# Inverse lengths of q and k by tile of 128 positions instead of by pair, and steps of two halves as two steps

**Profile.** One profiled execution on the slowest core, in us unless ns is written; L12 is line 12 of the kernel. 1 busy time (PEld: TensorE's weight loads), 2 busy tenths in 40 slices (PEclk: granted clock), 3 DMA queues, 4 the chain that ended last, 5 costly groups with the idle time before them and its releaser, 6 DMA issues.

```text
span 957.5 us, 19956 instructions
## 1 busy us (share of the span) xinstructions
PE 778.8 (81%) x7439; PEld 566.8 (59%) x7439; DVE 665.8 (70%) x1575; ACT 660.0 (69%) x1545; POOL 544.8 (57%) x326
## 2 busy tenths in 40 slices
PE   5977888778788888878879779878978888878884
PEld 5855656555565755555566665556666566556652
DVE  4667775868777866676786877576677766686732
ACT  2355758777776857868775866877676877768682
POOL 3176741858675544585766643393967762675700
PEclk9888999999999999999989989999899999999997
DMA  7000000000000000000000000000000000000000
GB/s 214 1 11 13 1 2 1 2 1 2 1 1 24 2 1 12 13 1 1 1 2 1 23 1 12 12 1 1 2 1 1 12 2 12 2 1 1 1 1 22
DMA packets 12710, 10.02 MB, mean 10 GB/s; under 512 B 1088, under 2 KB 11720, under 8 KB 12616
## 3 DMA queue, kind: packets, MB, share of 16 engines
q1 hardware_dynamic: 12616, 8.77, 3.0%
HBM read 6.67 MB, written 2.10 MB: 9 GB/s over the span
## 4 chain that ended last, share of the span: by engine, by line
PE 34%; DVE 22%; ACT 18%; issue 12%; POOL 12%; DMA 0%; POOLq 0%; SPq 0%; ACTq 0%; DVEq 0%
ACT probs L1040 6%; PE pair L737 6%; POOL roots L1561 5%; PE dense L894 4%; DVE qk L1285 3%; POOL qk L1609 3%; DVE space L1486 3%; PE mixed L783 3%; PE dense L975 2%; DVE neg_max L1307 2%; DVE q_norm L1491 2%; PE dense L858 2%; PE mixed L848 2%; PE dense L859 2%; PE dense L860 2%
## 5 line engine op out<-in xcount | busy, mean ns | idle before, releaser
L1609 POOL TENSOR_TENSOR qk<-space 128x512 f32<-128x512 f32 x128 | 178.8, 1402 | 26.1 <-DVE q_norm L1491 23.0
L1561 POOL TENSOR_TENSOR roots<-powers,minus_half 128x32 f32<-128x32 f32 (+1 forms) x33 | 174.8, 5296 | 17.0 <-DVE powers L1499 16.1
L1040 ACT ACTIVATE probs<-pair,neg_max 128x128 f32<-128x128 f32 x512 | 139.1, 397 | 11.3 <-DVE neg_max L1307 10.7
L975 PE MATMUL dense<-wq_hi,h_hi 128*128 128x512 f32 x192 | 93.6, 488 | 50.1 <-DVE space L1486 24.1
L1606 POOL TENSOR_TENSOR space<-space,tables 128x512 f32<-128x512 f32 x64 | 86.9, 1358 | 58.4 <-ACT space L1167 58.4
L1486 DVE TENSOR_TENSOR space<-dense,tables 128x512 f32<-128x512 f32 x128 | 87.5, 683 | 44.0 <-ACT space L1167 43.7
L1307 DVE TENSOR_REDUCE neg_max<-pair 128x4 f32<-128x512 f32 x128 | 81.3, 682 | 31.5 <-PE pair L822 31.4
L1163 ACT ACTIVATE squares<-dense 128x512 f32<-128x512 f32 x128 | 79.0, 618 | 32.6 <-PE dense L977 32.1
L737 PE MATMUL pair<-eye_s,probs 128*128 128x128 f32 x512 | 77.8, 285 | 24.5 <-ACT probs L1040 24.4
L1491 DVE TENSOR_REDUCE q_norm<-squares 128x8 f32<-128x512 f32 x128 | 86.4, 675 | 0.0
L975 PEld LDWEIGHTS dense<-wq_hi,h_hi 128*128 128x128 f32 x192 | 38.2, 199 | 78.8 <-issue 65.6
(11 more groups left out here) (210 smaller groups left out, 1880.7 us busy)
## 6 DMA issues: line engine op xcount, KB each, us to landing
x_in<-n_L_attn_embeddings_dram SPq DMA_DIRECT2D x8, 256.0 KB, 3.0
out_dram<-hn SPq DMA_DIRECT2D x8, 256.0 KB, 2.3
qk<-in_L_ffn_wqkv_dram SPq DMA_DIRECT2D x1, 1536.0 KB, 8.7
qk<-in_L_ffn_w_dram SPq DMA_DIRECT2D x1, 682.0 KB, 10.3
wo_s<-in_L_ffn_wo_dram SPq DMA_DIRECT2D x2, 256.0 KB
o_t<-in_L_wmod_dram SPq DMA_DIRECT2D x1, 384.0 KB, 4.2
band_s<-const_band_dram SPq DMA_DIRECT2D x1, 256.0 KB, 5.4
probs<-const_rotary_dram SPq DMA_DIRECT2D x1, 256.0 KB, 9.8
```

Of the source, the lines that this page charges most:

```text
L975: pe.matmul(to[:, :], h_hi[:, rows], wq_hi[:, layer, cols], start=True, stop=False)
L1040: last = act.activation(probs[:, ring, hh, :], banks[m][:, hh * P:(hh + 1) * P], ACT.Exp, bias=neg_max[:, ring, hh:hh + 1], scale=1.0)
L1561: return pool.tensor_tensor(to, of, minus_half[0:of.shape[0], 0:of.shape[-1]], ALU.pow)
L1609: pool.tensor_tensor(qk[s][:, t, m * INNER:(m + 1) * INNER], turned_c[:, t % 2, m, :], turned_s[:, t % 2, m, :], ALU.add).then_inc(added, 1)
```

**Starting point.**

| what | value |
|---|---|
| median of three executions | 955.89 us (953.37 to 961.61) |
| the profiled execution, span | 957.5 us |
| mean granted TensorE clock | 0.962 |
| TensorE matmuls busy | 778.8 us, 81% |
| VectorE busy | 665.8 us, 70% |
| ScalarE busy | 660.0 us, 69% |
| GpSimd busy | 544.8 us, 57% |
| chain that ended last | PE 34%, DVE 22%, ACT 18%, issue 12%, POOL 12% |
| GpSimd roots on that chain | 5% |
| VectorE scaling of q and k on that chain | 3% |

**Computes.**

```python
def l2norm(t):
    return t / jnp.clip(jnp.linalg.norm(t, axis=-1, keepdims=True), 1e-12)
...
qkv = h @ wqkv
q, k, v = jnp.split(qkv, 3, axis=-1)
q, k, v = (to_heads(q), to_heads(k), to_heads(v))       # 8 heads of 64
q = l2norm(q) * qs
k = l2norm(k) * ksc
q, k = rotary_xpos(q, k)
o = local_attention(q, k, v)                            # softmax(8 q k^T + mask) v, windows of 64
x = x + o.transpose(0, 2, 1, 3).reshape(b, n, INNER) @ wo
# then shift, layer norm, h @ w1 + b1, a * gelu(g), @ w2 + b2
```

**Change tried.** Three things change in form. First, `ORDER` becomes one flat list for each engine, with the turn written out (`1/2:` is turn 1, slot 2), and steps that did two halves in a loop (turn, score on VectorE and ScalarE, flip, mix, up on TensorE) or three chunks (down) become steps of their own, standing one behind the other where the old step stood. The wait and count bookkeeping goes with them: `turned` and `kept` become one semaphore each for q and k, and the step by which GpSimd multiplies the cosine part (`proj.cos`) is named apart from the sum behind it. Second, the PSUM bank of each use is read from a string of digits, `BANK_OF_USE`, which still goes 0, 1, 2 in rotation. Third, clamp, root and scaling go by tile instead of by pair of tiles: `proj.rsqrt.0 proj.rsqrt.1` stand where `proj.rsqrt.0` stood, and `proj.unit.2 proj.unit.3` where `a.unit` stood. The transposes of a tile wait for that tile's scaling alone.

```diff
-        0:proj.tile.0.1 0:a.mix.2 0:proj.tile.1.0 0:proj.tile.1.1 0:proj.rsqrt.0 0:a.mix.3 0:proj.tile.2.0
...
+        4/0:proj.tile.1.0 4/0:proj.tile.1.1 4/0:proj.rsqrt.0 4/0:proj.rsqrt.1 4/0:a.mix.3.0 4/0:a.mix.3.1
...
-        powers, roots, scratch = sb("powers", [P, 2, 32]), sb("roots", [P, 2, 32]), sb("scratch", [P, 1])
+        powers, roots, scratch = sb("powers", [P, TILES, 16]), sb("roots", [P, TILES, 16]), sb("scratch", [P, 1])
...
                 if what == "turn":
 
-                    pe.wait_ge(qk_ready, 2 * before + t // 2 + 1)
+                    m = step[3]
+                    pe.wait_ge(qk_ready, tau + 1)
...
-                    if past(tau - 1):
+                    if m == 0 and past(tau - 1):
                         pe.wait_ge(out_kept, tau - 1)
-                    if past(2 * tau - 2):
-                        pe.wait_ge(flip_kept, 2 * tau - 2)
-                    turn_four(banks[0], lambda k: qk[s][:, t, k * P:(k + 1) * P]).then_inc(turned, 1)
-                    turn_four(banks[1], lambda k: qk[s][:, t, INNER + k * P:INNER + (k + 1) * P]).then_inc(turned, 1)
+                    if m == 1 and past(2 * tau - 2):
+                        pe.wait_ge(mix_normed, 2 * tau - 2)
+                    turn_four(banks[m], lambda k: qk[s][:, t, m * INNER + k * P:m * INNER + (k + 1) * P]).then_inc(turned[m], 1)
...
-            def unit_length(s, before, p):
-
-                pair_ = 2 * before + p
-                dve.wait_ge(qk_rooted, pair_ + 1)
-                dve.wait_ge(added, 4 * pair_ + 4)
-                rows = qk[s][:, 2 * p:2 * p + 2, :].rearrange("p t (h d) -> p (t h) d", d=DH)
-                dve.tensor_tensor(rows, rows, roots[:, pair_ % 2, :].rearrange("p (h o) -> p h o", o=1)
-                                  .broadcast_to([P, 4 * HEADS, DH]), ALU.mult).then_inc(qk_ready, 1)
+            def unit_length(s, before, t):
+
+                tau = 4 * before + t
+                dve.wait_ge(qk_rooted, tau + 1)
+                dve.wait_ge(added, 2 * tau + 2)
+                rows = qk[s][:, t, :].rearrange("p (h d) -> p h d", d=DH)
+                dve.tensor_tensor(rows, rows, roots[:, t, :].rearrange("p (h o) -> p h o", o=1)
+                                  .broadcast_to([P, 2 * HEADS, DH]), ALU.mult).then_inc(qk_ready, 1)
...
                 elif what == "rsqrt":
-                    pair_ = 2 * before + step[2]
-                    dve.wait_ge(summed, 4 * pair_ + 4)
-                    if past(pair_ - 1):
-                        dve.wait_ge(qk_rooted, pair_ - 1)
-                    dve.tensor_scalar(powers[:, pair_ % 2, :], q_norm[:, :], 1e-24, None, ALU.max).then_inc(qk_powered, 1)
+                    t = step[2]
+                    tau = 4 * before + t
+                    dve.wait_ge(summed, 2 * tau + 2)
+                    if past(tau - 3):
+                        dve.wait_ge(qk_rooted, tau - 3)
+                    dve.tensor_scalar(powers[:, t, :], q_norm[:, 16 * (t % 2):16 * (t % 2) + 16], 1e-24, None,
+                                      ALU.max).then_inc(qk_powered, 1)
...
-            def unit_root(pair_):
-
-                pool.wait_ge(qk_powered, pair_ + 1)
-                if past(pair_ - 1):
-                    pool.wait_ge(qk_ready, pair_ - 1)
-                inverse_root(roots[:, pair_ % 2, :], powers[:, pair_ % 2, :]).then_inc(qk_rooted, 1)
+            def unit_root(tau):
+
+                pool.wait_ge(qk_powered, tau + 1)
+                if past(tau - 3):
+                    pool.wait_ge(qk_ready, tau - 3)
+                inverse_root(roots[:, tau % 4, :], powers[:, tau % 4, :]).then_inc(qk_rooted, 1)
```

More of the change, by code:

```diff
@@ L396, with __init__ @@
 class BankTurns:
-    def __init__(self, turns):
+    def __init__(self):
         self.place = {}
-        place = 0
-        for i in range(-1, turns + 1):
-            for turn, slot, step in ORDER["pe"][i + 1]:
-                for n in range(BANKS_OF.get(step[:2], 0) if step[0] != "a" else 0):
-                    self.place[(i + turn, slot, step, n)] = (place % DENSE_BANKS, place // DENSE_BANKS)
-                    place += 1
+        held = [0] * DENSE_BANKS
+        banks = iter(BANK_OF_USE)
+        for i, slot, step in ORDER["pe"]:
+            if step[:2] == (FF, "down") and step[2]:
+                continue
+            for n in range(BANKS_OF.get(step[:2], 0) if step[0] != "a" else 0):
+                b = int(next(banks))
+                self.place[(i, slot, step, n)] = (b, held[b])
+                held[b] += 1
     def of(self, i, slot, step, n=0):
@@ L427, in adaln_block @@
     turns = units // 2
-    bank_turns = BankTurns(turns)
+    bank_turns = BankTurns()
     with ExitStack() as ctx:
@@ L564, in adaln_block @@
         final_scaled = sem("final_scaled")
-        turned, kept, scored, maxed = sem("turned"), sem("kept"), sem("scored"), sem("maxed")
+        turned, kept = [sem("turned_q"), sem("turned_k")], [sem("kept_q"), sem("kept_k")]
+        scored, maxed = sem("scored"), sem("maxed")
         exped, flipped, flip_kept = sem("exped"), sem("flipped"), sem("flip_kept")
@@ L630, in every_turn @@
         def every_turn(eng, name, take):
-            for i in range(-1, turns + 1):
-                for turn, slot, step in ORDER[name][i + 1]:
-                    take(i + turn, slot, step)
+            for i, slot, step in ORDER[name]:
+                take(i, slot, step)
         def rot(layer, t, which):
@@ L658, in wait_halves_free @@
                 last, its_slot, which = halves_in_turn[at - 1]
-                step, n = ((FF, "up", 2), 1) if which == FF else ((PROJ, "tile", TILES - 1, 2), 0)
-                eng.wait_ge(*filled_at(last, its_slot, step, n))
+                step = (FF, "up", 2, 1) if which == FF else (PROJ, "tile", TILES - 1, 2)
+                eng.wait_ge(*filled_at(last, its_slot, step))
         block = ctx.enter_context(nc.Block())
@@ L827, in attention @@
                 elif what == "flip":
-                    for m in range(2):
-                        pe.wait_ge(exped, 2 * tau + m + 1)
-                        turn_four(banks[m], lambda k: probs[:, 2 * (t % 2) + m, k, :]).then_inc(flipped, 1)
+                    m = step[3]
+                    pe.wait_ge(exped, 2 * tau + m + 1)
+                    turn_four(banks[m], lambda k: probs[:, 2 * (t % 2) + m, k, :]).then_inc(flipped, 1)
                 elif what == "mix":
-                    for m in range(2):
-                        pe.wait_ge(flip_kept, 2 * tau + m + 1)
-                        if m == 0 and past(2 * tau):
+                    m = step[3]
@@ L836, in attention @@
+                    pe.wait_ge(flip_kept, 2 * tau + m + 1)
+                    if m == 0:
+                        if past(2 * tau):
                             pe.wait_ge(mix_normed, 2 * tau - 1)
-                        if t == 0 and m == 0:
-                            if past(before):
-                                pe.wait_ge(attended, before)
-                        if m == 0:
-                            pe.wait_ge(*read_at(i if slot else i - 1, (slot - 1) % 4, (PROJ, "tile", t, 2)))
@@ L844, in attention @@
-                        for hh in range(4):
-                            head = 2 * hh + m
-                            for w in range(2):
-                                values = v_cross[s][:, t // 2, head, :] if (t % 2 and w == 0) else v[s][:, t, head, :]
-                                last = pe.matmul((mixed, banks[1])[m][w * WIN:(w + 1) * WIN, hh * VW:(hh + 1) * VW],
-                                                 probs_t[:, 2 * (t % 2) + m, hh, w * WIN:(w + 1) * WIN], values,
-                                                 start=True, stop=True)
@@ L851, in attention @@
-                        last.then_inc(mixed_full, 1)
+                        if t == 0 and past(before):
+                            pe.wait_ge(attended, before)
+                    pe.wait_ge(*read_at(i if slot else i - 1, (slot - 1) % 4, (PROJ, "tile", t, 2)))
+                    for hh in range(4):
+                        head = 2 * hh + m
+                        for w in range(2):
+                            values = v_cross[s][:, t // 2, head, :] if (t % 2 and w == 0) else v[s][:, t, head, :]
+                            last = pe.matmul((mixed, banks[1])[m][w * WIN:(w + 1) * WIN, hh * VW:(hh + 1) * VW],
+                                             probs_t[:, 2 * (t % 2) + m, hh, w * WIN:(w + 1) * WIN], values,
+                                             start=True, stop=True)
@@ L852, in attention @@
+                    last.then_inc(mixed_full, 1)
                 elif what == "out":
@@ L879, in feed_forward @@
                     at, n = HID_CHUNKS[step[2]]
+                    base = (HID, 0)[step[3]]
                     pe.wait_ge(ff_lo, before + 1)
-                    for m, base in enumerate((HID, 0)):
-                        if refilled(i, slot, step, m):
```

(128 more changed lines are left out.)

824 lines of the change are left out of this document (462 added, 362 removed).

**Predicted.** No single engine was taken to bound the kernel (TensorE busy 81%); the chain hopping between engines was. Gains of 9 us against costs of 6 gave about -3 us: 953 us, with 941 to 967 us for 8 cases in 10.

**Effect.** Slower: a run takes 0.86% more time than it did.

The kernel after took 964.6 us (median of 14 executions, 962.05 to 970.1); the kernel before, on the same chips, 955.65 us (median of 14, 951.14 to 962.26). The ratio is 1.0086 with a 95% interval of 1.0059 to 1.0113: slower by about 8 us (956 x 0.0086; 8.95 us between the two medians). The profiled execution of after took 962.05 us, with a span of 960.2 us.

The account below looks back on a forecast made before the run.

Parts of the forecast that it names:

- I charge some 4 us: Added VectorE and GpSimd work of 27 us (19 and 8) costs only some 4, as these engines hold 34% of the chain.
- the split scaling: On VectorE, one scaling of 2.46 us becomes two of about 1.25 us; with the doubled clamp, 8 us added in all.
- the root: GpSimd's 128x16 power near 2.95 us; two cost about 0.6 us more than one, 32 times, 19 us.
- the early start behind the root: Where the chain runs through root and scaling, second tile ready 0.6 us sooner, about 9 passes: 5 us gained.
- the earlier transposes: Where only scaling is in the chain, first transpose starts 1.2 us earlier, about half kept: 3 or 4 us gained.
- the extra waits: More waits in TensorE's order may add 1 or 2 us.
- The rival named for the slower side: Extra GpSimd work delays rotated sums and low halves of h, early start little used: near 968 us; slower by over 1%, 0.22.
- The second clamp: VectorE's clamp of 0.18 us issued twice; with the scaling in two, about 0.25 us a pair, 8 us in all.

**Why the prediction was wrong.**

The forecast was 953 us, slightly faster, from 9 us of gains and 6 us of costs. The kernel became slower by 0.86% (964.6 us against 955.65; interval of the ratio 1.0059 to 1.0113). The time lies within the forecast range of 941 to 967 us, on the other side of no change.

**The main cause.** Two short instructions in place of one long one cost about 15 us on the way to the end, and the early start of the first half, which they make possible, gives back only about 7 us. Shown by putting parts back: with all three (clamp, root, scaling) by pair again the kernel took 958.89 us against 958.64 (ratio 1.0000); with only the scaling split 966.15 us (1.0085); with only clamp and root split 965.58 us (1.0081); with all split but the first tile's scaling made to wait for both tiles' roots 973.97 us (1.0156). The product of the two single ratios is 1.0167. The change itself, with the early start, is at 1.0086. Executions at like TensorE clock give 12.6 us and 5.5 us for the two: the balance is the same.

- **The step that failed: "I charge some 4 us" of the added work.** The extra work was summed to 27 us and charged at 4, because VectorE and GpSimd hold 34% of the chain; 34% of 27 would have been 9, and with 9 the sum comes out at 1 or 2 us slower instead of 3 faster. Measured, the added work was about this size (VectorE 16.7 us more, the roots 12.3 us more), but about 15 us came through when the early start was taken away (ratio 1.0156): the split scaling alone cost 8.1 us and clamp and root alone 7.8 us, of which about half goes with a lower TensorE clock in those executions. In a kernel whose chain hops from engine to engine, the scaling stands between a tile's rows and its transposes, and ahead of other VectorE steps that feed TensorE. A share of busy time, or of the chain, says too little of what an added instruction at that place costs.
- **Mis-sized: the split scaling at "about 1.25 us" a half.** Alone a half takes 1.22 us, but the mean is 1.47 us. The forecast had halved the mean of 2.46 us, in which waiting was already contained (undisturbed it is 2.29). GpSimd's sum or cosine product, which had to stand still behind the one long scaling, now gets in between the halves, and the second half waits for it: 2.28 us. At one such place the scaling took 3.44 us where it had taken 2.28. Of the 13.0 us that the scaling gained in busy time, 32 x (2.36 - 2.29) = 2.2 us are the fixed cost of a second instruction; the rest is this waiting. The forecast had no such wait. How the 8 us of time divide between the two was not isolated by a run.
- **Nearly right: the root.** The forecast for 128x16 was 2.95 us, from a line through the 128x4 and 128x32 rows; the trace shows 2.91 us at the median. The extra was put at 19 us and was 12.3, mostly since the line's upper end used a mean of 5.30 us with a tiny other form in it, where the 128x32 instruction alone takes 5.44. The root split alone (clamp and scaling by pair) cost 5.6 us (964.17 us, ratio 1.0058), 2.4 us at like clock.
- **About right where tested: the early start behind the root.** Its worth was put at 5 us: the second tile ready 0.6 us sooner, at about nine passes of the chain. With the first half made to wait for both roots the ratio moved from 1.0086 to 1.0156, about 7 us (3 to 11 by the intervals, 5.5 at like clock). VectorE, which sat idle until the root came, uses that time for the first half: its idle time ahead of the scaling is 4.4 us in the kernel after and 10.1 us without the early start. At one such place VectorE reached its next step 8.02 us after the first root's start, where the kernel before took 8.76. That can be had only at the six places in 32 pairs where VectorE waited for a root; the cost is paid in all of them.
- **Not tested: the earlier transposes.** The forecast counted another 3 or 4 us because a tile's transposes start behind that tile's half of the scaling. Every kernel with the scaling by tile keeps this, the one that took 973.97 us too, so no run gives its worth; the 8.1 us of the split scaling are net of it. The trace has TensorE's weight loads wait for the scaling 6.5 us before, 4.9 us after and 4.2 us with only the scaling split: some waiting goes, and what that is worth in time stays open.
- **Not seen: the extra waits.** Some 240 more semaphore instructions in TensorE's order were charged with 1 or 2 us; with them and the other cut steps alone the ratio is 1.0000 (0.9973 to 1.0027), which neither shows such a cost nor excludes it.
- **The rival named for the slower side** was that GpSimd's extra work would delay the sums behind it and little of the early start would be used, for 968 us. Its first half is right for the root (the root split alone cost 5.6 us, and GpSimd's share of the chain went from 12% to 16%). Its second half is not: the early start was used, and the split scaling on VectorE cost as much as GpSimd's part.

The second clamp is open within small bounds: putting the clamp alone back to one for each pair left the ratio at 1.0085 (1.0058 to 1.0111).

**What to carry to other kernels.**

Splitting an instruction so that its first part can start sooner pays only where the engine was waiting for that part's input; count those places (here six of 32 pairs), and set against them the cost of the second instruction at all places. When two engines hold each other up, one long instruction may be cheaper than two short ones, as it makes the other wait once and is not interrupted. Test such a change with the early start taken away: two opposing terms of 15 and 7 us look like a small cost in the sum. Compare executions at like clock too: it moved the price of one part from 7.8 to 3.7 us.

**What the runs showed of the hardware.**

VectorE's scaling and GpSimd's sums and products do not run side by side. In the kernel before, the 2.29 us scaling took 3.36 us when a GpSimd product of 1.29 us had begun 0.07 us ahead of it: 1.07 us more, most of what was left of the product. The other way round, two GpSimd sums that take 1.3 us each took 4.63 us with the scaling between. The Trainium skill, SBUF — State Buffer, section "SBUF: two separate sides", says that VectorE and GpSimd share a port pair as an exclusive lock, that whichever starts first has it for the whole instruction, and that this holds for a VectorE instruction with two SBUF inputs against a GpSimd instruction that reads SBUF. For the sums and products the trace agrees; the scaling reads the rows and the roots from SBUF. For the power it agrees one way only. A power that comes up behind a scaling waits: one of 128x4, 1.02 us alone, took 3.00 us when the scaling had begun 0.17 us ahead of it. But a scaling that comes up during a power does not wait: in the kernel after six halves began while a 128x16 power of 2.9 us was running, and took 1.21 to 1.23 us. Here the measurement decides: the power does not hold VectorE off for its whole length, and the early start rests on that, for the first half runs during the second root. A power behind a scaling, in the kernel before:

```profile
202.81 2.29 DVE L1285 TENSOR_TENSOR qk<-qk,roots 128x2048 f32<-128x2048 f32 x1
202.98 3.00 POOL L1561 TENSOR_TENSOR root_n<-power_n,minus_half 128x4 f32<-128x4 f32 x1 [1.55 <-DVE power_n L1334]
```

What was not expected is how the lock acts on a split: a GpSimd instruction that waits gets in at the boundary between two VectorE instructions. In the kernel after, 11 of 32 second halves were held up, nine of them back to back with the first half and two after a wait for the second root. GpSimd gained most of what VectorE lost: with only the scaling split it was busy 535.0 us instead of 544.8, VectorE 679.6 instead of 665.8, and the kernel was 8.1 us slower.

GpSimd's power has a small fixed part. Two of 128x16 in a row need 181.30 - 175.56 = 5.74 us from the first's start to the next instruction's start, one of 128x32 needs 183.22 - 177.82 = 5.40 us, so the second instruction costs about 0.34 us. The starts are used here because of the Trainium skill, Perfetto Trace Analysis, section "GPSIMD Engine Instruction", which advises the spacing of starts over the reported durations; by the durations it is 5.78 - 5.44 = 0.34 us as well, so here the two agree.
